# A mixture of experts on one core: all experts on all tiles, and routed tiles in their place

### What does this kernel compute?

```python
h = _layernorm(x) * (1 + ca) + sa
x = x + ga * attn(h)
h = _layernorm(x) * (1 + cb) + sb
x = x + gb * ffn(h)

# attn, for the 128 of 256 tokens of a sequence with the highest router scores
n1 = _ln(tok, ln1_w, ln1_b)
uv = n1 @ m_in_w
...
tok = tok + attn
n2 = _ln(tok, ln2_w, ln2_b)
logits = n2 @ moe_r_w + moe_r_b
rw, sel_e = jax.lax.top_k(jax.nn.softmax(logits, -1), TOPK)      # TOPK = 2 of E = 8
rw = rw / rw.sum(-1, keepdims=True)
gate = jnp.zeros((N, E), x.dtype).at[jnp.arange(N)[:, None], sel_e].add(rw)
h1 = gelu(jnp.einsum('nd,edh->enh', n2, moe_w1) + moe_b1[:, None, :])        # h = 512
eo = jnp.einsum('enh,ehd->end', h1, moe_w2) + moe_b2[:, None, :]
tok = tok + jnp.einsum('end,ne->nd', eo, gate)
out = h.at[sorted_idx].set(tok * w[..., None])

# ffn, 352 hidden
h = silu(fp4_linear(x, w_gate)) * fp4_linear(x, w_up)
return fp4_linear(h, w_down)
```

### Which lines change?

Every selected token now goes only to its two experts. Tokens of sequences 0 to 3, and of 4 to 7, form two routed groups. In each, the copies of tokens are counted by expert, scattered to a DRAM table in which each expert's rows begin on a tile boundary (15 tiles of 128 rows), read back, transposed and passed through the one expert whose weights were fetched for that tile into a ring of 8 buffers. The results go to DRAM, are gathered back by token, weighed by ScalarE, and summed by TensorE with identity products, as are the outputs. ScalarE applies the norms that VectorE applied. No `spare` step is left in the order. The diff, cut to its core:

```diff
+ROWS = NMOD - 2
...
-CHUNKS = ((0, 0, 2), (1, 2, 2), (2, 4, 2), (2, 6, 1), (2, 7, 1))
-UNITS = ((0, 1, 0, 2), (0, 0, 0, 2), (1, 1, 2, 2), (1, 0, 2, 2), (2, 1, 4, 4), (2, 0, 4, 2), (2, 0, 6, 1), (2, 0, 7, 1))
+ROUTED = ((0, 4), (4, 4))
+NR = len(ROUTED)
+RT = 4
+SLOTS = RT * 2 + E - 1
+RING = 8
+WROW = HID + HC * D + HC
+XS = 12
+PIECES = ((0, 4), (4, 8), (8, 12), (12, SLOTS))
+UNITS = ((0, 1, 0, 2), (1, 1, 2, 2), (2, 1, 4, 4), (0, 0, 0, 2), (1, 0, 2, 2), (2, 0, 4, 2), (2, 0, 6, 1), (2, 0, 7, 1))
 ON_DVE = (6, 7)
+BY_SILU = (5, 6, 7)
...
 PE_ORDER = """
+modT.0.0 mod.0.0-1 modh.0.1 modh.0.0 wT.0.0 hT.0.0 hr.0.0 wM.0.0 srow.0.0 scol.0.0 gbT.0.0 hT.1.0 hr.1.0 srow.1.0
...
+attn.2.0 h2T.1.0 n2.2.0 gu.1.0 logits.2.0 gu.1.1 xT.0.0 h2T.0.0 up.0.0 gu.0.0 up.0.1 xT.0.1 up.0.2 down.0.0 up.0.3
+down.0.1 xT.0.2 down.0.2 up.0.4 down.0.3 up.0.5 count.1.0 xT.0.3 down.0.4-5 up.0.6-7 gu.0.1 down.0.6 gateT.2.0
+down.0.7 up.0.8-9 down.0.8 up.0.10 down.0.9 up.0.11 down.0.10 up.0.12 down.0.11 up.0.13 down.0.12 h2T.2.0 up.0.14
+down.0.13 hqT.1.0 xT.1.0 gu.2.0 down.0.14 gu.2.1 up.1.0-1 gu.2.2 down.1.0 xT.1.1 up.1.2-3 down.1.1 gu.2.3 xT.1.2-3
+up.1.4 down.1.2 up.1.5 down.1.3 dn.1.0 up.1.6 down.1.4 moe.4.0 up.1.7 moe.3.0 down.1.5 up.1.8 down.1.6 up.1.9
+down.1.7 up.1.10 down.1.8 up.1.11 down.1.9 up.1.12 down.1.10-11 up.1.13-14 down.1.12-13 hqT.0.0 down.1.14 h2T.3.0
+dn.0.0 gu.3.0 hqT.2.0 gu.3.1 h2T.4.0 yx.1.0 gu.4.0 yx.0.0 gu.4.1 dn.2.0 hqT.2.1 moe.5.0 dn.2.1 hqT.3.0 moe.7.0
...
-            for e in range(E):
-                sp.dma_start(w1_s[:, e, :], moe_w1[:, e, :]).then_inc(ld_w1[e], 16)
-                sp.dma_start(w2_s[:, e, :, :], moe_w2[:, e, :, :]).then_inc(ld_w2[e], 16)
...
+            for kind, a, i in SP:
+                if kind == "w":
+                    j = a * SLOTS + i
+                    sp.wait_ge(expert_ready, N_EXPERT[("expert", a, 0)])
+                    if j >= RING:
+                        wait_down(sp, *divmod(j - RING, SLOTS))
+                    e = sp.value_load(expert[0:1, a, i:i + 1], min_val=0, max_val=E - 1)
+                    sp.dma_start(w_ring[:, j % RING, :], moe_w[bass.DynSlice(e, 1), :, :].rearrange("o p c -> (o p) c")
+                                 ).then_inc(ld_w[j % RING], 16)
+                elif kind == "xs":
+                    s0, s1 = PIECES[i]
+                    sp.wait_ge(scattered[a], 2 * RT * 16)
+                    for r, q in ((r, q) for r in range(a + 1) for q in range(len(PIECES))):
+                        if q % (XS // 4) == i % (XS // 4) and (r, q) < (a, i) and r >= a - 1:
+                            wait_aux_full(sp, "xT", r, q, 0)
+                    sp.dma_start(xs[:, s0 % XS:s0 % XS + s1 - s0, :], rows_in[a][s0 * P:s1 * P, :].rearrange("(s p) d -> p s d", p=P)
+                                 ).then_inc(ld_xs[i], 16)
+                elif kind == "ys":
+                    s0, s1 = 4 * i, min(4 * i + 4, SLOTS)
+                    for s in range(s0, s1, 2):
+                        wait_aux_taken(sp, "down", a, s, 0)
+                    sp.dma_start(rows_out[a][s0 * P:s1 * P, :].rearrange("(s p) d -> p s d", p=P), ys[:, s0:s1, :]
+                                 ).then_inc(ys_stored[a], 16)
...
+                elif kind == "scat":
+                    b = ROUTED[a][0] + i % RT
+                    g = next(g for g, (b0, nb) in enumerate(GROUPS) if b0 <= b < b0 + nb)
+                    pool.wait_ge(slot_ready, N_SLOT[("slot", a, 0)])
+                    pool.wait_ge(n2x_ready, N_N2[("n2c", g, 0)])
+                    pool.wait_ge(zeroed[a], 16)
+                    nc.gpsimd.indirect_dma_start(
+                        out=rows_in[a][:, :], out_offset=bass.IndirectOffsetOnAxis(ap=slot_ix[:, a, i:i + 1], axis=0),
+                        in_=n2x[:, b, :], in_offset=None).then_inc(scattered[a], 16)
+                elif kind == "back":
+                    t, k = divmod(i, 2)
+                    pool.wait_ge(ys_stored[a], 16 * ((SLOTS + 3) // 4))
+                    if a > 0:
+                        wait_aux_full(pool, "moe", UNIT_OF[ROUTED[a - 1][0] + t], 0, 0)
+                    else:
+                        wait_aux_full(pool, "hr", NG - 1, 0, 0)
+                    nc.gpsimd.indirect_dma_start(
+                        out=yg[:, k * RT + t, :], out_offset=None, in_=rows_out[a][:, :],
+                        in_offset=bass.IndirectOffsetOnAxis(ap=slot_ix[:, a, k * RT + t:k * RT + t + 1], axis=0)
+                    ).then_inc(y_back[ROUTED[a][0] + t], 16)
...
+                elif kind == "hn":
+                    n, c0 = LN[("h", a)], GROUPS[a][0] * HALVES
+                    act.wait_ge(shift_ready, N_SHIFT[("lnB", a, 0)])
+                    for t in range(4 * i, 4 * i + 4):
+                        last = A.activation(hx[:, c0 + t, 0:D], hx[:, c0 + t, 0:D], ACT.Identity, scale=rstd[:, n, t:t + 1],
+                                            bias=shift[:, n, t:t + 1])
+                    last.then_inc(hn_ready, 1)
...
+                elif kind == "ev":
+                    s0, s1 = 2 * i, min(2 * i + 2, SLOTS)
+                    wait_aux_full(act, "down", a, s0, 0)
+                    if a > 0:
+                        act.wait_ge(ys_stored[a - 1], 16 * ((SLOTS + 3) // 4))
+                    else:
+                        act.wait_ge(d_ready, NG)
+                    A.activation(ys[:, s0:s1, :], aux("down", a, s0, 0)[:, 0:(s1 - s0) * D].rearrange(
+                        "p (s d) -> p s d", d=D), ACT.Copy).then_inc(aux_taken("down", a, s0, 0), 1)
+                elif kind == "weigh":
+                    _, _, first, tiles = UNITS[a]
+                    r = routed_of(first)
+                    act.wait_ge(gate_2_ready, N_GATE_2[("gsel", r, 0)])
+                    for t in range(first, first + tiles):
+                        act.wait_ge(y_back[t], 32)
+                        for k in range(2):
+                            c = k * RT + t - ROUTED[r][0]
+                            last = A.activation(yg[:, c, :], yg[:, c, :], ACT.Copy, scale=gate_2[:, r, c:c + 1])
+                    last.then_inc(weighed, 1)
...
-                elif kind == "acc":
-                    _, first, tiles = CHUNKS[a]
-                    m = MOE[(a, i)]
-                    dve.wait_ge(down_full, m + 1)
-                    for t in range(tiles):
-                        b = first + t
-                        last = V.scalar_tensor_tensor(acc[:, b, :], down_ps[:, t, :], gate[:, b, i:i + 1], acc[:, b, :],
-                                                      ALU.mult, ALU.add)
-                    last.then_inc(down_done, 1)
-                    dve.wait_ge(down_done, m + 1)
...
+                elif kind == "slot":
+                    src = aux("count", a, 0, 0)
+                    total = src[:, RT * E:(RT + 1) * E]
+                    wait_aux_full(dve, "count", a, 0, 0)
+                    link(V.scalar_tensor_tensor(n_over[:], ramp[:, 0:RT].unsqueeze(1).broadcast_to([P, E, RT]), float(P),
+                                                total.unsqueeze(2).broadcast_to([P, E, RT]), ALU.mult, ALU.is_lt))
+                    link(V.reduce_sum(n_tiles[:], n_over[:], AX_X))
+                    link(V.tensor_tensor(n_below[:], n_tiles[:].unsqueeze(1).broadcast_to([P, E, E]), lower8[:], ALU.mult))
+                    link(V.reduce_sum(first_t[:], n_below[:], AX_X))
+                    V.scalar_tensor_tensor(pos_e[:], first_t[:].unsqueeze(1).broadcast_to([P, RT, E]), float(P),
+                                           src[:, 0:RT * E].rearrange("p (t e) -> p t e", e=E), ALU.mult, ALU.add
+                                           ).then_inc(aux_taken("count", a, 0, 0), 1)
+                    wait_aux_taken(dve, "count", a, 0, 0)
+                    link(V.tensor_tensor(pos_c[:], chosen[:], pos_e[:].rearrange("p t e -> p (t e)").unsqueeze(1
+                                         ).broadcast_to([P, 2, RT * E]), ALU.mult))
+                    link(V.reduce_sum(slot_f[:], pos_c[:].rearrange("p k (t e) -> p (k t) e", e=E), AX_X))
+                    V.tensor_copy(slot_ix[:, a, :], slot_f[:]).then_inc(slot_ready, 1)
+                elif kind == "expert":
+                    link(V.tensor_tensor(after_t[:], first_t[:], n_tiles[:], ALU.add))
+                    link(V.tensor_tensor(past[:], ramp[:, 0:SLOTS].unsqueeze(2).broadcast_to([P, SLOTS, E]),
+                                         after_t[:].unsqueeze(1).broadcast_to([P, SLOTS, E]), ALU.is_ge))
+                    link(V.reduce_sum(n_past[:], past[:], AX_X))
+                    V.tensor_scalar(expert[:, a, :], n_past[:], float(E - 1), None, ALU.min).then_inc(expert_ready, 1)
...
                 if kind == "spare":
-
                     pe.wait_ge(consts, 1)
-                    for _ in range(a):
-                        mm(up_ps[1][:], ones_b[:], lower[:].rearrange("p h s -> p (h s)"))
+                    wait_aux_free(*key)
+                    for n in range(a):
```

(135 more changed lines are left out.)

506 lines of the change are left out of this document (310 added, 196 removed).

### What does the profiler show before the change?

The page is one execution under the profiler, slowest core; times in us unless marked ns, Lnnn a source line. Parts: engine busy times, 40 slices in busy tenths (PEclk is TensorE's granted clock), DMA queues, the critical chain, the costliest instruction groups (busy, mean ns, idle before and its releaser), DMA issues.

```text
span 243.2 us, 4483 instructions
## 1 busy us (share of the span) xinstructions
PE 216.8 (89%) x1416; PEld 176.8 (73%) x1421; DVE 198.6 (82%) x657; ACT 128.7 (53%) x340; POOL 80.7 (33%) x103
## 2 busy tenths in 40 slices
PE   2998998998979999988999999989999998996970
PEld 1354667798968769867887788978878987984740
DVE  4789998999998999993875979969978996789950
ACT  2253656976925954653754545643555656542320
POOL 7591127501562100470021121012422250653861
PEclk9999999999988999999999999999999999999796
DMA  6699682200010000010000000000000000000100
GB/s 157 175 323 368 220 312 68 58 0 0 13 34 3 0 0 0 12 35 1 3 0 0 0 3 1 0 3 0 3 22 1 0 26 0 13 32 1 35 32 22
DMA packets 9126, 12.01 MB, mean 49 GB/s; under 512 B 1184, under 2 KB 5256, under 8 KB 9104
## 3 DMA queue, kind: packets, MB, share of 16 engines
q1 hardware_dynamic: 8080, 9.63, 12.0%
q0 software_dynamic: 1024, 2.10, 3.0%
HBM read 10.65 MB, written 1.07 MB: 48 GB/s over the span
## 4 chain that ended last, share of the span: by engine, by line
DVE 47%; PE 35%; issue 9%; DMA 2%; ACT 2%; POOL 2%; SPq 0%; DVEq 0%; ACTq 0%
PE aux_ps L1085 12%; PE up_ps L1085 11%; PE down_ps L1085 10%; DVE acc L1002 6%; DVE qa L797 4%; DVE q_am L784 3%; DVE stats L754 3%; PE aux_ps L1088 3%; DVE qa L798 2%; DVE hh L1058 2%; DVE hh L1054 2%; DVE ffa L1034 2%; DVE q_ri L786 2%; DVE qa L788 2%; DVE q_sc L785 1%
## 5 line engine op out<-in xcount | busy, mean ns | idle before, releaser
L693 ACT ACTIVATE h1T<-up_ps,par 128x256 f32<-128x256 f32 (+1 forms) x160 | 57.3, 429 | 39.4 <-PE up_ps L1085 37.7
L1085 PE MATMUL down_ps<-w_s,h1T 128*128 128x128 f32 x512 | 65.8, 279 | 5.0 <-DVE acc L1002 5.0
L1085 PEld LDWEIGHTS down_ps<-w_s,h1T 128*128 128x128 f32 x512 | 62.1, 193 | 9.9 <-issue 8.9
L1085 PE MATMUL up_ps<-n2T,w_s 128*128 128x256 f32 (+1 forms) x320 | 66.0, 344 | 0.9 <-ACT h1T L693 0.9
L1085 PEld LDWEIGHTS up_ps<-n2T,w_s 128*128 128x128 f32 x320 | 50.5, 193 | 6.9 <-issue 2.2
L1002 DVE SCALAR_TENSOR_TENSOR acc<-down_ps,gate,acc 128x128 f32<-128x128 f32 x64 | 20.1, 346 | 14.3 <-PE down_ps L1085 13.9
L504 POOL TENSOR_TENSOR rstd<-veps,half_pow 128x2 f32<-128x2 f32 (+3 forms) x17 | 15.2, 896 | 44.1 <-DVE veps L759 43.9
L410 POOL TENSOR_TENSOR hq<-qa,q_sc 128x704 f32<-128x704 f32 x7 | 9.7, 1391 | 42.9 <-DVE qa L798 42.9
L578 ACT ACTIVATE qb<-qa 128x704 f32<-128x704 f32 (+5 forms) x20 | 11.5, 573 | 22.9 <-DVE qa L788 22.9
L1085 PE MATMUL aux_ps<-w_guT,h2T 128*128 128x352 f32 x64 | 22.8, 480 | 0.0
L521 POOL DMA_INDIRECT xp<-x_dram,row_ix x16 | 16.3, 1022 | 16.5 <-DVE row_ix L904 13.2
(11 more groups left out here) (189 smaller groups left out, 340.1 us busy)
## 6 DMA issues: line engine op xcount, KB each, us to landing
w_s<-moe_w_dram SPq DMA_DIRECT2D x16, 256.0 KB, 5.5
mod_r<-mod_dram SPq DMA_DIRECT2D x1, 2048.0 KB, 7.6
mod_r<-mod_dram SPq DMA_DIRECT2D x1, 768.0 KB, 4.4
hx<-x_dram SPq DMA_DIRECT2D x2, 256.0 KB, 4.0
hx<-x_dram SPq DMA_DIRECT2D x1, 512.0 KB, 6.3
wmod_s<-wmod_dram SPq DMA_DIRECT2D x1, 256.0 KB, 4.6
w_in_s<-w_in_dram SPq DMA_DIRECT2D x1, 256.0 KB, 5.5
w_gu_s<-w_gu_dram SPq DMA_DIRECT2D x2, 128.0 KB, 5.6
```

Source lines behind the costliest of these rows:

```text
L693: last = A.activation(h1T[:, m % 2, hc, 0:n], up_ps[j % UP_BANKS][:, h * n:(h + 1) * n], ACT.Gelu, bias=col("moe_b1", e * HC + hc))
L1085: return nc.tensor.matmul(o, lhsT=l, rhs=r, start=start, stop=stop)
```

### What were the times without the change?

| | before |
|---|---|
| time, median of 3 runs | 244.77 us (244.59 to 247.06) |
| the profiled execution's span | 243.2 us |
| TensorE products (PE) busy | 216.8 us, 89%, 1416 instructions |
| VectorE (DVE) busy | 198.6 us, 82%, 657 instructions |
| ScalarE (ACT) busy | 128.7 us, 53%, 340 instructions |
| GpSimd (POOL) busy | 80.7 us, 33%, 103 instructions |
| moved by DMA | 12.01 MB |
| the chain that ended last | DVE 47%, PE 35%, issue 9% |

### What happened to the run time?

Slower: a run takes 13.3% more time than it did.

| | before | after |
|---|---|---|
| time, median | 244.81 us of 4 runs (244.59 to 247.06) | 277.68 us of 4 runs (275.56 to 279.43) |
| the profiled execution's span | 243.2 us | 277.5 us |
| TensorE busy | 216.8 us, 89% | 209.8 us, 76% |
| VectorE busy | 198.6 us, 82% | 169.9 us, 61% |
| GpSimd busy | 80.7 us, 33% | 108.7 us, 39% |

The ratio of the times is 1.133, with a 95% interval of 1.126 to 1.139: the change makes the kernel 33 us slower. The forecast was 219 us. Ratios here leave disturbed runs out; medians and ranges do not.

What follows compares the result with a forecast made beforehand. The prediction took serial pieces as the bound: a front set by VectorE (78 us), experts with feed-forward (85) and a chained feed-forward tail (45), together 208 us; 11 us for slower products made 219 us, 8 chances in 10 between 204 and 239.

Steps and rivals of the forecast that it cites:

- A saving of 61 us of TensorE: In the experts: 64 expert-tile pairs of about 115 us on TensorE become 30 routed tiles of about 54 us.
- Experts with the feed-forward part woven in, about 85 us: After the front: 30 routed expert tiles with feed-forward products woven in take about 85 us.
- the lower clock through the experts: In the experts: TensorE's clock stays low, doubling their 54 us, ending near 255 us; slower by over 1% had chance 0.12.
- a sum of 208 us: Whole kernel: front 78 us, experts about 85 us and remaining feed-forward about 45 us, before adding for slower products.
- The front takes 78 us, set by VectorE: Before the experts: the front of all tiles runs almost whole, an estimated 78 us, set by VectorE.
- 11 us for slower products without the spare ones: In front and tail: TensorE idles more without spare products, its clock falls, and slower products add 11 us.
- A tail of 45 us: After the experts: the last tiles' remaining feed-forward, chained through VectorE's quantising and the return gathers, takes about 45 us.

### Why was the prediction wrong?

The forecast was 219 us and faster; the kernel takes 277.68 us, 13.3% slower. **The main cause: in place of one stretch in which all groups overlapped, routing leaves a long front in which TensorE runs slow (16 us) and a tail that waits for the way back of the experts' results (17 us).** The two prices were measured; the lost overlap is read from the traces. With 146 spare products (products whose results nothing reads) put into the front to hold its clock up, the kernel took 261.79 us, 16 us less (ratio 1.133 to 1.059). With the gathers, weighing and sums of the way back left out as well it took 245.24 us, another 17 us less (ratio 0.988, 0.978 to 0.998). Together the two are as large as the whole loss of 33 us. The way back is work that the kernel needs, though, and 17 us is the price of all of it, not what a better order would save. With both gone the kernel is still hardly faster than before, though its experts' products are 69 us shorter: the rest went into the longer front and tail.

Where the saved time went is an account of the traces. The experts' stretch runs from the first expert product to the last, the front lies before it and the tail behind:

| us | front | experts | tail | span |
|---|---|---|---|---|
| before | 40.0 | 175.3 | 27.9 | 243.2 |
| after | 131.7 | 78.1 | 67.7 | 277.5 |
| after, clock of the front held up | 106.6 | 80.9 | 68.3 | 255.8 |
| spare products as above, and no way back | 112.5 | 73.8 | 58.2 | 244.5 |

The experts' stretch lost 97 us, the other two gained 132. In the last row the stretch is 101.5 us shorter than before, and the front and tail are 102.8 us longer. Before, one sequence pair's experts ran on TensorE while other groups were still in the front or already in the feed-forward part: tokens were still being placed at 97.2 us, 57 us after the first expert product. After, the last were placed at 90.0 us, 42 us ahead of it: the experts of four sequences wait for the routing of all four, and the feed-forward part waits for their way back. TensorE's idle time went from 26 to 68 us.

Point by point:

- **"A saving of 61 us of TensorE": right, and not worth 61 us.** The experts' products take 62.8 us busy after, against 131.8 before: 69 us less. But a saving is worth its size only where that engine stays the one that ends last.
- **"Experts with the feed-forward part woven in, about 85 us": right in size.** They take 78 us, TensorE is busy 71.78 us of it, and the granted clock is 1.00. So the rival on which a slower outcome was staked, the lower clock through the experts, did not happen; the time was slower for another reason. Its price was off as well: doubling 54 us and adding them to a sum of 208 us gives 262 us, not 255, and by the placing products (422 ns against 275) the lower level makes a product 1.5 times as long, not twice.
- **"The front takes 78 us, set by VectorE": the step that failed most.** It took 131.7 us. VectorE was busy 81 of the first 131, so its work was sized about right, but it does not set the front. The forecast took the busy time of one engine where the front is a chain across all of them: placing on TensorE, norms, routing, slots, then scatters of about 1 us each on GpSimd, with a norm's root queued behind eight of them. It priced the scatters and put no term for them into the front; they hold GpSimd from 106.29 to 116.60 us. With its clock held up (0.91 to 1.00) the front still took 106.6 us, 29 us more than forecast.
- **"11 us for slower products without the spare ones": right mechanism, too small.** It measured 16 us by the medians and 25 us in the front of the traces, in the front alone, where the forecast counted the tail too. The 11 us were judged by a stretch of the old tail (220 to 243 us, clock 0.83); in the routed front the products are on the chain, and the tokens' placing products took 422 ns against 275 ns with spare products. Without its spare products the kernel before lost only 5 us (250.08 us): its experts began at 44 us, and its clock was 0.99 from 40 to 222 us.
- **The 16 added shift steps** (an 8-row product in each placing of a tile) look like a third cause: left out alone they gave 16 us back (262.14 us). But without them the untouched placing products fell from 457 to 339 ns in the mean, and with spare products in place leaving the shift out gave 2 us (259.6 against 261.79), inside the intervals. In the main it is the same loss, taken away by another hand.
- **"A tail of 45 us": it is 68 us.** Spare products did not shorten it: with 72 more of them there the clock in the tail rose from 0.85 to 0.95 and the kernel was 3 us slower. Without the way back it is 58 us, so 10 us of the 23 missed lie there. The rest, by the trace, is the feed-forward part of four sequences, a chain through VectorE, GpSimd and TensorE that the experts no longer cover; no run took it apart.

What the 106.6 us front is made of is not settled. The traces name GpSimd's written order: from the first of the eight scatters to the root that the next norm needs, 13 us pass in both kernels (106.29 to 119.18 us, and 84.49 to 97.48 us with the clock held up). No run took it apart. Nor is it known whether experts woven into the front in a better order would help. One such order, with 12 expert tiles fed by rows that need no routing, took 306.17 us; by its trace the woven steps stood ahead of the front's own chain.

The Trainium skill ("TensorE: Matmul & The Clock Gate", section "What's actually happening") names two states of this clock, 1.2 and 2.4 GHz. The trace agrees: 1.00 in the experts, 0.51 from 73 to 104 us.

### What carries over to other kernels?

Before pricing a saving in products, ask where the saved engine's work stands: products that filled a stretch in which other groups' fronts and tails were hidden take that cover away with them. Sum a serial front or tail along its chain of waits, not by the busy time of one engine, give every queue on it a term, and price TensorE's products there at both levels of its clock. When two omissions each give back the same time, run both together before adding them.

### What did the runs show of the hardware that was not expected?

- The granted clock of a stretch can mislead. After, the clock column says 1.00 from 28 to 45 us and 0.99 from 45 to 73, while no placing product (of tokens, by a permutation) took less than 422 ns; in kernels whose clock was held up the median is 275 ns. The Trainium skill warns of it ("TensorE: Matmul & The Clock Gate", section "Seeing it yourself": the clock's trace events have been seen to be unreliable). Read the duration of a known product beside the clock.
- From 73 to 104 us the clock was at 0.51, the lower of its two levels, in a stretch in which TensorE hardly paused by the trace (27.70 of 31 us). A high busy share in the page is thus no sign of the full clock. With 146 spare products put in (35 us busy), the clock from 60 to 106 us, about the same part of the work, was 1.00.
- With the sixteen 8-row products left out of the placing of tokens, and nothing else changed, the placing products went from a median of 422 ns (mean 457) to 275 ns (mean 339). Each value is from one trace, and why it is so was not tested.
- The products of one kernel took 209.8 us at the mixed clock and 173.5 us with the clock of the front held up: what TensorE is busy with before is no measure of what it will be busy with after, if the clock moves.
- A gather or scatter by index holds GpSimd for about 1 us (means of 1002 to 1066 ns by group). Eight scatters took its queue from 106.29 to 116.60 us, and a root of 1.07 us that the next norm needed ran behind them and two gathers.
